# Second attention's sums in split f32r passes, in a two-attention and mixture-of-experts block on 8 cores of a Trainium2 chip

## The chip, the cores and the metric

The kernel runs on the 8 cores of one Trainium2 chip. Each core works alone on 4 of the 32 images. The metric is the device time of the slowest core in microseconds (us). The profile that is shown is one execution, taken on core 0; its times count from the core's first instruction.

## What is computed

An image has 128 channels and 1024 positions (tokens). All is float32.

```
x = x + proj(softmax(q k^T / sqrt(C)) v)      # q, k, v from group_norm(x); attention over the 1024 positions
t = tokens(x)                                 # 1024 x 128
xn = ln(t);  c = xn / |xn|
t = t + softmax((c c^T)^2) @ xn               # the second attention: "gram", "exp1", "context"
y = ln(t)
t = t + shared_ffn(y) + routed_ffn(y)         # silu(gate) * up, down; 8 experts of 64, the best 2 per token
```

## The kernel before

**Tiles.** An image's 1024 tokens are T = 8 tiles of 128; a half (k) is 512 columns, 4 tiles, one PSUM bank. There are three PSUM slots of two banks each, and two more banks, `total`, in which the long sums are made (`SUMS`, in order of their use). `USES` is the written-out order in which the steps take the three slots in turn: a step may fill its slot when the step three places before it has been read.

**Passes.** Products whose operands were split into a high part (f32r, the operand rounded) and a low part (the rest) are made in three f32r passes: hi x hi, hi x lo, lo x hi. This is so for the queries, the scores, the gram tiles, the gates and ups. `three_wide` does it for a 128x1024 tile: six matmuls of 512 columns. Others are plain float32 products, which the profile shows as two records each: the first attention's sum `attend` (L894), the second's sum `context_tile` (L939), the values (L867), `down` (L989, L993) and all transposes (L904, L912, L919, L950).

**First attention of an image n.** `queries` (L814 to L816) gives u; ACT makes `u_hi` (`query_hi`, L620), DVE `u_lo` (`query_lo`, L1327). For each tile t: `scores(n, t)` (L820 to L823), `row_max` on DVE (L1261), `exp0` on ACT (L554) into `e0`. The exponentials must be turned before `attend(n, t)`. For image 0 PE does it: `turn_weights(t)`, 8 transposes (L904), and ACT's `read_turned(t)` copies them to `e0T`. For images 1 to 3 DVE turns blocks of 32x32 (`transpose_blocks`, L1269) into the double buffer `blocks`, and 16 DMAs per pair of tiles (`move_blocks(n, r, a)`, 4 DMAs each, L347 on SP's queue, some on ACT's) put the blocks in place in `e0T`. `read_attended`, `turn_attended` and `add_attended` bring the sum to tokens.

**Second attention.** `ln1_stats_half`, `ln1_variance` (DVE), `ln1_powers` (POOL), `cosine_tokens` (DVE), `turn_cosine` (PE), `cosine_hi` (ACT) and `cosine_lo` (DVE) make the normed tokens. `normed1_half` makes `x1`. For each tile: `gram(n, t)` (three_wide), then `exp1(n, t)` on ACT: Square out of PSUM (L578) and Exp in place (L580) in `e1[:, t]`, and `context_tile(n, t)`: 8 products with `e1[:, t, tile(i)]` as weights and `x1`'s tile moving, 128x128 each, so that the sum comes out with tokens on the partitions. `add_context` (L1302) adds it to the tokens, and layer norm, router, shared expert, experts, `weigh` (L454 on POOL, L1347 on DVE) and `down` follow.

**Order.** Each of the five engines has its program written out as one list over all four images; the lists interleave the images and are what sets the order. Engines meet at semaphores alone. SP's list holds loads, block moves, the spread of the combine weights and the stores, one queue in order.

## Time and profile before

| | |
|---|---|
| runs shown | 358.2, 378.9, 406.24 us (median 378.9) |
| the profiled execution | 357.35 us; spans of the cores 354.6 to 355.6 us |
| core 0's span | 355.6 us, granted TensorE clock 0.990 |
| PE, DVE, ACT, POOL busy | 343.2, 226.8, 180.0, 59.2 us |
| DMA | 29.02 MB; 160 issues of block moves on SP, 32 on ACT |

PE is TensorE's matmuls, PEld its weight loads, which lie beside them. Matmuls are pipelined: a matmul's own duration (some 390 ns for 512 columns) is longer than its distance to the next; what a tile costs is read from the distances in the chain. Idle time of an engine that is not the bound costs nothing.

### The profile page before, as it was taken

How to read it: one execution, taken by the hardware profiler on the slowest of the kernel's cores; microseconds unless marked ns; L12 is line 12 of the kernel's file. 1: busy time of each engine (PE TensorE's matmuls, PEld its weight loads, DVE VectorE, ACT ScalarE, POOL GpSimd, SP SyncE). 2: the span in 40 equal slices, each digit the busy share in tenths (PEclk: the TensorE clock that was granted, in tenths of full speed). 3: DMA queues.
4: the chain of work that ended last, by engine and by line, in shares of the span. 5: the costliest groups of instructions: out<-in, count | busy, mean ns of one | idle time of the engine just before them, and what ended most of it. 6: DMA issues, size and time to landing. Idle time of an engine off the chain costs nothing.

```text
span 355.6 us, 6187 instructions; the slowest of 8 cores (354.6 to 355.6 us)
## 1 busy us (share of the span) xinstructions
PE 343.2 (97%) x2301; PEld 308.8 (87%) x2301; DVE 226.8 (64%) x593; ACT 180.0 (51%) x260; POOL 59.2 (17%) x56
## 2 busy tenths in 40 slices
PE   5799999999999999999999999999999999999996
PEld 4679989788898999888899999888899999888785
DVE  2576489988896886757748286645632635578543
ACT  1466762465776515336785312349865767234320
POOL 2300000330205410025120010031300100250050
PEclk9899999999999999999999998999999999999999
DMA  5320105565555352081154535052100000730281
GB/s 148 103 63 2 62 1 132 120 131 132 131 117 130 71 125 45 8 212 24 41 153 91 118 70 125 6 155 83 60 2 0 3 0 2 154 85 31 45 220 65
DMA packets 27630, 29.02 MB, mean 82 GB/s; under 512 B 7184, under 2 KB 20944, under 8 KB 27600
## 3 DMA queue, kind: packets, MB, share of 16 engines
q1 hardware_dynamic: 22912, 24.10, 27.8%
q10 hardware_dynamic: 4688, 4.53, 5.0%
q8 instruction: 18, 0.29, 0.4%
q14 instruction: 12, 0.10, 0.1%
HBM read 13.80 MB, written 2.23 MB: 45 GB/s over the span
## 4 chain that ended last, share of the span: by engine, by line
PE 86%; SPq 4%; DVE 3%; DMA 3%; ACT 2%; issue 1%; ACTq 1%; DVEq 0%
PE total L939 16%; PE total L894 13%; PE slot L820 8%; PE slot L821 8%; PE total L993 8%; PE slot L823 8%; PE slot L814 5%; PE slot L816 5%; PE slot L815 5%; SPq L347 4%; PE total L989 2%; DMA proj_b_rows<-in_L_conv_proj_b 2%; PE slot L904 2%; PE slot L961 1%; PE slot L963 1%; PE slot L867 1%
## 5 line engine op out<-in xcount | busy, mean ns | idle before, releaser
L894 PE MATMUL total<-e0T,values 128*128 128x128 f32 x512 | 62.9, 280 | 1.0 <-ACT values L534 0.5
L894 PEld LDWEIGHTS total<-e0T,values 128*128 128x128 f32 x512 | 61.2, 195 | 2.8 <-issue 0.8
L939 PEld LDWEIGHTS total<-x,e 128*128 128x128 f32 x512 | 59.7, 192 | 1.1
L939 PE MATMUL total<-x,e 128*128 128x128 f32 x512 | 60.2, 275 | 0.0
L1261 DVE TENSOR_REDUCE negmax<-slot 128x1 f32<-128x1024 f32 x32 | 38.9, 1221 | 18.9 <-PE slot L823 18.2
L554 ACT ACTIVATE e<-slot,negmax 128x1024 f32<-128x1024 f32 x32 | 35.6, 1113 | 25.3 <-DVE negmax L1261 16.0
L578 ACT ACTIVATE e<-slot 128x1024 f32<-128x1024 f32 x32 | 32.6, 1018 | 22.0 <-PE slot L823 21.0
L604 ACT ACTIVATE silu<-slot 128x512 f32<-128x512 f32 x32 | 19.2, 599 | 38.1 <-PE slot L816 35.9
L454 POOL TENSOR_TENSOR e0T<-e0T 128x512 f32<-128x512 f32 x16 | 21.4, 1359 | 101.2 <-DMA e0T<-combine_scratch 100.9
L580 ACT ACTIVATE e<-e 128x1024 f32<-128x1024 f32 x32 | 33.9, 1060 | 0.9
L1340 DVE TENSOR_TENSOR e0T<-silu,slot 128x512 f32<-128x512 f32 x32 | 21.9, 684 | 19.0 <-ACT silu L604 18.8
L1269 DVE STREAM_TRANSPOSE blocks<-e 128x1024 f32<-128x1024 f32 x24 | 29.5, 1233 | 5.3 <-DMA e0T<-blocks 4.2
L993 PE MATMUL total<-routed_down,e0T 128*128 128x128 f32 x256 | 32.4, 278 | 0.0
L993 PEld LDWEIGHTS total<-routed_down,e0T 128*128 128x128 f32 x256 | 30.6, 191 | 1.6
L820 PE MATMUL slot<-h_hi,u_hi 128*128 128x512 f32 x64 | 26.5, 415 | 1.1 <-DVE u_lo L1327 0.7
L821 PE MATMUL slot<-h_lo,u_hi 128*128 128x512 f32 x64 | 25.1, 392 | 0.0
L481 POOL TENSOR_TENSOR ln_pow<-ln_base,exponents 128x16 f32<-128x16 f32 x4 | 11.6, 2909 | 52.0 <-DVE ln_base L1504 52.0
L820 PE MATMUL slot<-cos_hi 128*128 128x512 f32 x48 | 20.0, 418 | 0.0
L823 PE MATMUL slot<-h_hi,u_lo 128*128 128x512 f32 x64 | 19.8, 391 | 0.0
L821 PE MATMUL slot<-cos_lo,cos_hi 128*128 128x512 f32 x48 | 18.8, 393 | 0.0
L461 POOL TENSOR_TENSOR imageT<-imageT,vp_bias_rows 128x1024 f32<-128x1024 f32 x4 | 9.6, 2396 | 44.9 <-DMA imageT<-in_x_tokens 41.4
L1302 DVE SCALAR_TENSOR_TENSOR tokens<-total,e_rrows,tokens 128x128 f32<-128x128 f32 x32 | 8.7, 343 | 12.0 <-PE total L939 12.0
(175 smaller groups left out, 594.5 us busy)
## 6 DMA issues: line engine op xcount, KB each, us to landing
e0T<-blocks SPq DMA_DIRECT2D x160, 64.0 KB, 2.0
e0T<-combine_scratch SPq DMA_DIRECT2D x24, 256.0 KB, 6.5
image<-in_x SPq DMA_DIRECT2D x8, 256.0 KB, 3.9
imageT<-in_x_tokens SPq DMA_DIRECT2D x4, 512.0 KB, 4.5
e0T<-blocks ACTq DMA_DIRECT2D x32, 64.0 KB, 2.1
out<-tokens SPq DMA_DIRECT2D x8, 256.0 KB, 2.0
e0T<-combine_scratch ACTq DMA_DIRECT2D x8, 256.0 KB, 4.6
e<-in_L_ffn_W_gate SPq DMA_DIRECT2D x1, 256.0 KB, 4.4
```

What stands on the lines that cost most here:

```text
L554: eng.activation(e0[:, t % 2, :], whole(slot), ACT.Exp, bias=negmax[:, t:t + 1], accum_out=den[:, t:t + 1]).then_inc(slot_read[slot], 1)
L578: eng.activation(e1[:, t, :], whole(slot), ACT.Square).then_inc(slot_read[slot], 1)
L580: eng.activation(e1[:, t, :], e1[:, t, :], ACT.Exp, accum_out=e1_rows[:, n % 2, t:t + 1])\
L820: eng.matmul(slots[slot][:, k, :], a_hi, b_hi[:, cols(k)], start=True, stop=False)
L821: eng.matmul(slots[slot][:, k, :], a_hi, b_lo[:, cols(k)], start=False, stop=False)
L823: last = eng.matmul(slots[slot][:, k, :], a_lo, b_hi[:, cols(k)], start=False, stop=True)
L894: last = eng.matmul(total[k][:, tile(j)].rearrange("p (a j) -> p a j", a=QUADS), values[:, m, :], exps[:, m], start=(m == 0), stop=(m == T ...
L939: last = eng.matmul(total[k][:, tile(j)], e1[:, t, tile(i)], x1[n % 2][:, t, :], start=(t == 0 and j == 0), stop=(t == T - 1 and j == TK - ...
L993: last = eng.matmul(total[k][:, tile(j)], hidden[:, q, tile(k * TK + j)], routed_down[:, q, :], start=False, stop=(q == Q - 1 and j == TK ...
L1261: eng.tensor_reduce(negmax[:, t:t + 1], whole(slot), AX.X, ALU.max, negate=True).then_inc(max_done, 1)
L1269: eng.transpose(blocks[:, pair % 2, :, half, :].rearrange("p c (m j) -> p m c j", j=32), e0[:, t % 2, :].rearrange("p (m c i) -> p m c i", ...
L1340: eng.tensor_tensor(hidden[:, q, cols(k)], silu[:, slot, :], slots[slot][:, 1, :], ALU.mult)\
```

## The change

1. `context_tile` of images 0 to 2 (`WIDE`) is made in three split passes with `x1`'s tile as weights and 512 columns of the exponentials moving, as `three_wide` does. The sum comes out with channels on the partitions, so `read_context` (ACT, both banks), `turn_context` (PE, 8 transposes, a slot of its own in `USES`) are new, and `add_context` reads the slot. The parts are made by `e1_high` (ACT copy), `e1_low` (DVE subtraction), `x1_high` (DVE), `x1_low` (POOL). Image 3 keeps the old form.
2. `e1` shrinks from 8 tiles to a ring of 3, beside rings of 4 for `e1_hi` and `e1_lo`; `x1` from 2 buffers to 1.
3. Image 0's tiles 4 to 7 are turned as those of the other images (8 moves more), tiles 0 to 3 by PE as before.
4. u of image 0 is made by halves; scores(0, 0) wait for the first half alone.
5. `split_weight` moves from DVE to POOL, h_lo of image 1 from DVE to POOL, some moves and spreads between SP and ACT.
6. All five lists, `USES` and the loads at the start get new orders. The DMA scratch is set to 1024.

```diff
+TURNED_FIRST = 4
+RING = 4
+RAW = 3
+WIDE = (0, 1, 2)
...
         def moved(n, r):
-            return PAIRS * (n - 1) + r
+            return PAIRS * n + r - TURNED_FIRST // 2
...
             load_image(0)
+            load_tokens(0)
             load_group()
-            load_tokens(0)
             load_image(1)
             load_experts()
+            move_blocks(0, 2, 3)
+            move_blocks(0, 2, 2)
             load_image(2)
...
+            move_blocks(0, 2, 0)
+            move_blocks(0, 3, 2)
+            move_blocks(0, 3, 1)
+            move_blocks(0, 3, 3)
+            move_blocks(0, 3, 0)
+            for i in range(0, 4):
+                move_blocks(1, 0, i)
...
+            def x1_low(n):
+                eng.wait_ge(x1_hi_done, WIDE.index(n) + 1)
+                eng.tensor_tensor(x1_lo[:, :, :], x1[:, :, :], x1_hi[:, :, :].bitcast(F32), ALU.subtract)\
+                   .then_inc(x1_lo_done, 1)
...
+            def read_context(n, k):
+                wait_turned(eng, "context", n)
+                eng.wait_ge(total_filled[k], SUM_PLACE["context", n] + 1)
+                copy(by_channel[:, cols(k)], total[k][:, :]).then_inc(total_read[k], 1)
...
+                if i >= RAW:
+                    if (i - RAW) // T in WIDE:
+                        wait_split(eng, LOW, e1_lo_done, *TILES[i - RAW])
+                    else:
+                        wait_context(eng, *TILES[i - RAW])
...
+            def e1_high(n, t):
+                i = T * n + t
+                if i >= RING and (i - RING) // T in WIDE:
+                    wait_context(eng, *divmod(i - RING, T))
+                eng.wait_ge(e1_done, i + 1)
+                copy(e1_hi[:, i % RING, :], e1[:, i % RAW, :]).then_inc(e1_hi_done["ACT"], 1)
...
+                wait_split(eng, LOW, e1_lo_done, n, t)
+                hi, lo = e1_hi[:, i % RING, :], e1_lo[:, i % RING, :]
+                for k in range(K):
+                    eng.matmul(total[k][:, :], x1_hi[:, t, :], hi[:, cols(k)], start=(t == 0), stop=False)
+                    eng.matmul(total[k][:, :], x1_hi[:, t, :], lo[:, cols(k)], start=False, stop=False)
+                for k in range(K):
+                    last = eng.matmul(total[k][:, :], x1_lo[:, t, :], hi[:, cols(k)], start=False, stop=(t == T - 1))
...
+            def turn_context(n, k):
+                eng.wait_ge(total_read[k], SUM_PLACE["context", n] + 1)
+                slot = fill(n, "context")
+                for j in range(TK):
+                    t = k * TK + j
+                    last = eng.transpose(slots[slot][:, k, tile(j)], by_channel[:, tile(t)], ident[:, :])
+                last.then_inc(context_turned if k == 0 else slot_filled[slot], 1)
...
             fold_queries()
-            fold_values()
             warm_up(2)
             warm_up(1)
+            fold_values()
             queries(0)
+            scores(0, 0)
+            scores(0, 1)
             project_values(0)
-            for i in range(0, 3):
-                scores(0, i)
             turn_weights(0)
+            group_means(1)
+            scores(0, 2)
+            turn_weights(1)
             scores(0, 3)
...
+            def e1_low(n, t):
+                i = T * n + t
+                wait_split(eng, HIGH, e1_hi_done, n, t)
+                if i >= RING and (i - RING) // T in WIDE:
+                    wait_context(eng, *divmod(i - RING, T))
+                eng.tensor_tensor(e1_lo[:, i % RING, :], e1[:, i % RAW, :], e1_hi[:, i % RING, :].bitcast(F32),
+                                  ALU.subtract)\
+                   .then_inc(e1_lo_done["DVE"], 1)
+
+            def x1_high(n):
+                eng.wait_ge(normed1_done, K * (n + 1))
+                eng.tensor_copy(x1_hi[:, :, :], x1[:, :, :]).then_inc(x1_hi_done, 1)
```

The new order of DVE's list over the first stretch, from the first row_max to the last e1_low of image 0, holds 24 row_max, 18 transpose_blocks, 8 e1_low and one x1_high. PE's list ends this stretch with `scores(2, 7)`, `context_tile(0, 3)` to `context_tile(0, 7)`, and goes on with turn_context(0, 0), turn_cosine(1, 0), turn_context(0, 1) and attend(2, 0) to attend(2, 4).

## Rows read from the trace of the kernel before

**Rows 1.** The page, span and busy time of each engine.
```profile
span 355.6 us, 6187 instructions; the slowest of 8 cores (354.6 to 355.6 us)
PE 343.2 (97%) x2301; PEld 308.8 (87%) x2301; DVE 226.8 (64%) x593; ACT 180.0 (51%) x260; POOL 59.2 (17%) x56
```
**Rows 2.** Waits of PE: who waited for whom; us in total, times, longest.
```profile
PE total L1001 <- POOL group_mean L446: 3.3, 1, 3.3
PE slot L961 <- DVE x_lo L1321: 1.2, 2, 0.6
```
**Rows 3.** Busy time by stretch: PE, PEld, DVE, ACT, POOL; granted clock, DMA share, GB/s.
```profile
17.40:124.30 106.90, 105.53 (x715) 95.03 (x716) 84.20 (x188) 64.34 (x94) 17.71 (x11) 1.00 0.39 91
124.30:355.60 231.30, 226.42 (x1531) 203.48 (x1529) 135.57 (x387) 110.55 (x159) 36.19 (x23) 0.99 0.30 74
```
**Rows 4.** The chain of waits: start us, us, what; PE's pieces.
```profile
35.15 0.87 PE slot L904 x8
118.99 5.36 PE total L939 x48
176.68 0.45 PE slot L823 x2
178.04 0.45 PE slot L823 x2
179.42 0.46 PE slot L823 x2
209.35 0.44 PE slot L919 x4
```
**Rows 5.** Timeline of the start: start us, us, instruction, idle before it.
```profile
10.08 0.16 DVE L1460 TENSOR_TENSOR gn_scale<-gn_rstd,gnw 128x1 f32<-128x1 f32 x1 [0.69 <-POOL gn_rstd L475]
...
13.93 0.45 PE L814 MATMUL slot<-h_hi,qk_hi 128*128 128x512 f32 x1
14.90 1.11 ACT L620 ACTIVATE u_hi<-slot,qk_bias 128x1024 fp32r<-128x1024 f32 x1 [2.72 <-PE slot L816]
16.05 1.28 DVE L1327 SCALAR_TENSOR_TENSOR u_lo<-slot,qk_bias,u_hi 128x1024 fp32r<-128x1024 f32 x1 [2.67 <-ACT u_hi L620]
17.39 0.50 PE L820 MATMUL slot<-h_hi,u_hi 128*128 128x512 f32 x1 [0.74 <-DVE u_lo L1327]
```
**Rows 6.** Groups of DVE by form: xcount, busy us, mean ns, idle before.
```profile
L1269 DVE STREAM_TRANSPOSE blocks<-e 128x1024 f32<-128x1024 f32 x24 | 29.5, 1233 | 5.3 <-DMA e0T<-blocks 4.2 <-ACT e L554 1.0
L1476 DVE TENSOR_TENSOR h_lo<-h_full,h_hi 128x512 fp32r<-128x512 f32 x4 | 2.6, 689 | 0.2 <-ACT h_hi L614 0.2
L1251 DVE CAST up_hi<-e 128x512 fp32r<-128x512 f32 x1 | 0.9, 915 | 0.0
L1251 DVE CAST gate_hi<-e 128x512 fp32r<-128x512 f32 x1 | 0.4, 385 | 0.0
```
**Rows 7.** Groups of ACT by form.
```profile
L580 ACT ACTIVATE e<-e 128x1024 f32<-128x1024 f32 x32 | 33.9, 1060 | 0.9
L534 ACT ACTIVATE e0T<-slot 128x1024 f32<-128x1024 f32 x8 | 8.2, 1022 | 1.7 <-PE slot L904 1.7
L534 ACT ACTIVATE attended<-total 128x512 f32<-128x512 f32 x8 | 4.8, 596 | 8.5 <-PE total L894 5.5 <-issue 3.0
```
**Rows 8.** The chain of waits: SP's issues of block moves, and their landing.
```profile
59.71 0.60 SPq L347
...
76.03 0.60 SPq L347
76.67 2.28 DMA e0T<-blocks
```
**Rows 9.** L1347's instructions, ns min/median/max; then the timeline around 160 us.
```profile
L1347 DVE TENSOR_TENSOR e0T<-e0T x16: 648/685/1380, 157.7 to 348.7; 128x512 f32<-128x512 f32 x16
160.09 2.99 POOL L454 TENSOR_TENSOR e0T<-e0T 128x512 f32<-128x512 f32 x2 [1.97 <-DMA e0T<-combine_scratch]
160.56 1.38 DVE L1347 TENSOR_TENSOR e0T<-e0T 128x512 f32<-128x512 f32 x1
```

More of the change, by code:

```diff
@@ L65 @@
 SUM_PLACE = {use: i for i, use in enumerate(SUMS)}
+TURNED = [(name, n) for name, n in SUMS if name == "attended" or name == "context" and n in WIDE]
 def place(n, *use):
@@ L615, in h_high, with query_hi @@
                    .then_inc(h_hi_done, len(halves))
-            def query_hi(n):
+            def query_hi(n, *halves):
                 slot, before = place(n, "query")
-                eng.wait_ge(slot_filled[slot], before + 1)
-                eng.activation(u_hi[:, :], whole(slot), ACT.Identity, bias=qk_bias[:, 0:1]).then_inc(u_hi_done, 1)
+                part = slice(halves[0] * CHUNK, (halves[-1] + 1) * CHUNK)
+                if n == 0 and halves == (0,):
+                    eng.wait_ge(first_query_half, 1)
+                else:
+                    eng.wait_ge(slot_filled[slot], before + 1)
+                eng.activation(u_hi[:, part], whole(slot)[:, part], ACT.Identity, bias=qk_bias[:, 0:1])\
+                   .then_inc(u_hi_done, len(halves))
             def read_values(n):
@@ L701, in _ @@
             exp0(1, 7)
-            query_hi(2)
+            query_hi(2, 0, 1)
             exp1(0, 0)
-            move_blocks(1, 3, 1)
+            exp1(0, 1)
+            e1_high(0, 0)
+            exp0(2, 0)
+            exp0(2, 1)
+            e1_high(0, 1)
+            exp0(2, 2)
             read_attended(1, 0)
-            for i in range(0, 3):
-                exp0(2, i)
-            exp1(0, 1)
+            exp1(0, 2)
+            e1_high(0, 2)
             exp0(2, 3)
-            exp1(0, 2)
+            exp1(0, 3)
@@ new lines, in _ @@
+            gate_silu(0, 1, 0)
+            spread_load(0, 1, 1)
+            exp1(1, 1)
+            exp0(3, 0)
+            gate_silu(0, 1, 1)
+            gate_silu(0, 1, 2)
+            e1_high(1, 1)
+            gate_silu(0, 1, 3)
+            exp1(1, 2)
+            exp0(3, 1)
+            exp1(1, 3)
+            exp0(3, 2)
+            e1_high(1, 2)
+            e1_high(1, 3)
+            exp0(3, 3)
+            exp1(1, 4)
+            exp1(1, 5)
+            e1_high(1, 4)
+            exp1(1, 6)
@@ L767, in _ @@
-            gate_silu(1, 1, 0)
-            spread_load(1, 1, 1)
-            exp1(2, 0)
-            gate_silu(1, 1, 1)
-            gate_silu(1, 1, 2)
-            exp1(2, 1)
-            gate_silu(1, 1, 3)
-            for i in range(2, 7):
-                exp1(2, i)
+            exp1(2, 3)
+            for i in range(0, 4):
+                gate_silu(1, 1, i)
+            e1_high(2, 3)
+            exp1(2, 4)
+            exp1(2, 5)
+            e1_high(2, 4)
+            exp1(2, 6)
+            e1_high(2, 5)
@@ L776, in _ @@
+            e1_high(2, 6)
+            exp1(2, 7)
+            e1_high(2, 7)
             cosine_hi(3, 0)
             cosine_hi(3, 1)
-            exp1(2, 7)
+            read_context(2, 0)
+            read_context(2, 1)
             for i in range(0, 4):
@@ L1210, in _ @@
             down(2, 0, 3)
+            down(2, 1, 0)
             shared(3)
[L1212 removed]
+            for i in range(1, 4):
                 down(2, 1, i)
@@ L1646, in _ @@
             ln2_variance(0)
-            query_lo(3)
+            transpose_blocks(2, 6)
+            transpose_blocks(2, 7)
             normalise2(0)
-            normed1_half(1, 0)
+            divide(2, 0)
+            h_exact(3)
             normed2_lo(0)
```

822 lines of the change are left out of this document (459 added, 363 removed).

## The prediction

> **What bounds the kernel now.** I read the page's busy times first, then the waits of TensorE, two stretches of the busy times by stretch, the chain of waits, and last the groups of VectorE and ScalarE. TensorE (PE) is busy 343.2 of 355.6 us [rows 1], and the idle time in front of its instructions is small and known by name: 3.3 us before the first constants exist, and afterwards pieces of half a microsecond such as the router's wait for x2_lo [rows 2]. The reader is to see a kernel in which a microsecond of PE work taken out is a microsecond gained, as long as nobody else becomes late. Who could become late is in [rows 3]: from 17.4 us (first scores) to 124.3 us (last context tile of image 0) PE is busy 105.5 of 106.9 us and VectorE (DVE) already 84.2, against 135.6 of 231.3 us in the rest. ScalarE (ACT) has 64.3 in the first stretch. So the saving is PE's, and the danger is DVE in the first third.
>
> **PE work removed and added.** A context tile of the old form is 8 fp32 products of 128x128, and three of them in a row take 5.36 us, so 1.79 each [rows 4]. The new form (x1's tile as weights in two parts, the exponentials of 512 columns moving, six passes) has exactly the shape of a scores or gram tile, also two halves of three passes. The last pieces of three gram tiles in a row end at 177.13, 178.49 and 179.88, two tiles in 2.75 us, so one is 1.38 us [rows 4]. That is 0.41 less a tile, 3.3 an image, 9.8 us for three. The sums now come out by channel and must be turned: 8 transposes per image, and four take 0.44 us [rows 4], so 3 x 0.88 = 2.6 us more. turn_weights for tiles 4 to 7 of image 0 falls away: 4 x 0.87 [rows 4] = 3.5 us less. Net 10.7 us of PE work less, of which 3.3 + 3.5 lie in the first stretch and 6.5 - 2.6 = 3.9 behind it.
>
> **The start.** Today scores(0, 0) starts at 17.39, behind a whole-width u_hi of 1.11 us and a whole-width u_lo of 1.28 that follow the second half of the queries [rows 5]; project_values fills most of that wait. In the new order the first half of u_hi and u_lo follows the first half of the queries. Half-width ACT and DVE operations are 0.60 and 0.69 us [rows 6, 7]. The second half's first pass starts at 13.93 [rows 5], so the first half is done about then; 13.95 + 0.60 + 0.69 and two hand-overs of some 0.05 put scores(0, 0) near 15.4, 1.9 us earlier (2.0 by the bare sum). But project_values(0), 1.8 us of PE work, now lies after it and is no longer free cover: it is work inside the stretch. What remains is that it fills the wait for the first exponentials instead. fold_values is moved right ahead of the queries, and load_tokens(0) ahead of load_group. I cost both at nothing: the bias of the projection and the tokens have to land by then anyway, and gnw and gnb are wanted only at about 10.1 us [rows 5]. If the 512 KB in front of them hold them back it costs up to 0.5 us.
>
> **The first stretch, new.** PE: 105.5 - 3.3 - 3.5 + 1.8 = 100.5 us of work from first scores to the last context tile of image 0, where 106.9 us pass today. DVE, from the groups: 84.2, plus two more block transposes by then (four of image 0, but two of image 2 are put later), 2 x 1.23; plus eight e1_low, bounded by the two-input subtraction of half the width, 2 x 0.69 = 1.38 and by the transposes of full width, 1.23 [rows 6], for which I take 1.24 as fixed costs are paid once: 9.9; plus x1_high, between 2 x 0.385 and 2 x 0.915 [rows 6], taken as 0.8; less split_weight (3.8, now POOL's), h_lo of image 1 (1.4, POOL's), h_exact(3) and cosine_tokens(1) (3.9, now behind the stretch). Sum 89.5 of about 100 us. Today it is 84.2 of 106.9, and its waits for PE are the slack; that slack goes from 23 to 11 us.
>
> Following the orders by hand with these durations, the PE waits that I find are: group_means(1) behind channel_moments(1) about 0.8; scores(0, 4) and scores(1, 0) behind exp0 and query_lo(1), which now stands behind four more transposes, 0.3 and 0.9; turn_attended(0, 1), which now has no tile between it and attend(0, 7) and so waits for the copy of 0.60 us [rows 7], 0.6; attend(0, 6) and attend(1, 0) behind the DMAs, 0.4 to 0.6 each. That is 3.5 to 4 us where 1.4 are today. From scores(2, 0) on DVE has no gap at all until e1_low(0, 7), and the context tiles 5 to 7 follow it within half a microsecond. The work of 100.5 plus these waits is 104 to 104.5; the walk itself, which carries bare durations, ends at 103.1. I take 103.5, 3.4 less than today. The other edits there (divide's wait for add_attended, project_values' for h_full, the narrower e1, the smaller DMA scratch) wait for things that are done earlier in the same order, or move nothing: nothing, and under 0.2 us if divide should ever stand alone. bias_tokens(0) now stands behind h_lo of image 1 and three splits on POOL, all of it over some 6 us before add_attended(0, 0) wants it.
>
> **DMA issues.** A block move is 4 issues of 0.60 to 0.64 us, 2.5 us of SP's queue, and lands 2.3 us after its last issue [rows 8]. Eight more moves are added (7 on SP, 1 on ACT), 17.5 us of SP's queue between 33 and 52 us, a time in which SP waits today. Behind them stand image 1's moves: the last one of pair (0, 3) lands about 54 us, attend(0, 6) needs it at 54; image 1's first pair lands about 64, attend(1, 0) wants it at 63. That is the 1 us above, and it is the tightest place of SP. load_image(2) stands behind two moves, and channel_moments(2) wants it 5 us later.
>
> **Later stages.** ACT gets 24 e1_high, between the 1.02 us of a copy out of PSUM and the 1.06 of an SBUF to SBUF pass [rows 7]: 25 us, 6 read_context of 0.60, and loses 4 read_turned of 1.02: 180 + 25 + 3.6 - 4.1 = 204.5 of about 348 us. Table loads don't grow: I count as many changes between Silu and Exp in the new order as in the old. Each context of images 0 to 2 has a new wait: read_context must copy a bank, 0.6 us, before turn_context; one gram or nothing stands between, so 0.4 us each, 1.2 us in all. In image 1's contexts, gram(1, 1) to context(1, 7), I count 45 us of PE work against 40 each of ACT (seven exp1 of some 2.3 us, eight copies, seven exp0, three table loads) and DVE. With both near 90% and in a chain (gram, square, exp, high, low, context), I add 0.8 us. The ring of three raw buffers makes exp1(3, t) wait for context_tile(3, t - 3); followed its tiles come out just in time, so nothing.
>
> **Sum.** 355.6; its earlier start -1.9; first stretch -3.4; PE work behind it -3.9; waits there +2.0; collisions with POOL (next paragraph) +0.5. That is 348.9 us of span, and with the 1.75 us that the profiled execution's time (357.35) has beyond its span, 350.6; rounded, 350.5 us, 1.9% under 357.35. The median of the runs shown is 378.9, and the profiled execution lies near the lowest of them, 358.2. The forecast is for executions like these two; I don't correct it to the median.
>
> **Two SBUF inputs against POOL.** A weigh on DVE takes 0.65 to 0.69 us, but one took 1.38: it started at 160.56 while POOL's own weighs ran from 160.09 [rows 9]. e1_low is of this kind, and x1_low (one of 2.4 us per image) comes onto POOL. In the stretch where DVE has no gap POOL has about 10 of 30 us, so of 8 e1_low some two meet it, at half a POOL operation each, 0.5 to 1.2 us in all: I take 0.5 us for what PE sees. The Trainium skill, page SBUF — State Buffer, section SBUF: two separate sides, states it as an exclusive lock: a VectorE operation with two SBUF inputs and a GpSimd operation that reads SBUF shut each other out for the whole instruction. The row agrees with it. Taken at its full word, every overlap costs up to a whole POOL operation, and the same stretch would lose 4 to 6 us instead of 0.5.
>
> **The rivals.**
> *DVE becomes the bound of the first stretch (chance 0.22).* Its slack is halved and sits in the wrong place. If e1_low is 1.38 (8 x 0.14 = 1.1 us more), x1_high 1.8 (1.0 more), and four collisions cost 1.2 each, DVE is 7 us longer from scores(2, 0) on and PE follows for about 6 of them: 356. The lock that the Trainium skill's page SBUF — State Buffer states would do just this. Against it speaks that the context tiles can be late and attend(2, 0..4), 9 us, needs nothing of DVE.
> *SP's queue and coupling turn it slower (0.10).* The place: pair (0, 2) and (0, 3) of image 0 in front of image 1's moves. If a move costs 3.1 us of the queue instead of 2.5, or load_image(2) waits, each of some 26 moves is 0.6 later, 16 us at the end of image 1's moves, of which the cover there (4 us) comes off: 350.5 + 12 = 362.5, and 3.1 or more takes it above 364.5. The point from which it decides is a move of 2.8 us. Against it: all issues from 59.7 to 76.7 keep 0.60 to 0.64 [rows 8].
> *All waits are covered (0.22).* The new orders hide the turns and the waits as today's hide theirs, and of 10.7 + 1.9 - 1.8 = 10.8 us all but half a microsecond comes out: 347. For it speaks that PE has only 1.4 us of waits in the stretch today despite a chain of the same kind.
> *The forecast, 348 to 353 (0.46).*
>
> **How the numbers follow.** 2% of 357.35 is 7.1 us, so the border is 350.2; a measurement of this kernel can tell about 2% from no change. Faster: all of the third rival and half of the forecast, 0.22 + 0.24 = 0.46. Slower by over 2% (above 364.5): the larger part of the second rival, 0.08. Within 2%: 0.46, the other half of the forecast, the first rival and the rest of the second. The range leaves out the second rival, 0.10, and the lower end of the third and the upper of the first, some 0.08: 345 to 358.
>
> **What would show it.** Right: context tiles of 1.38 us; PE busy about 333 us; scores(0, 0) near 15.4 us; DVE about 89% from there to e1_low(0, 7); PE's waits for e1_lo, DMA and read_context together under 5 us. Wrong: a wait of PE on e1_lo of several microseconds (first rival), an attend of image 0 or 1 waiting for blocks by more than 2 us (second), context tiles at other than the gram tile's time, or PE at its lower clock level in a stretch that is full today (today it is 1.00 in the first stretch and 0.99 in the rest [rows 3]).

## The result, and the profile after

The median of 18 runs is 362.3 us, against 359.5 of the kernel before in as many runs: a ratio of 1.008, with an interval of 1.0052 to 1.0109. So the change makes no difference of 2%, and what it makes is a loss of 0.8%. The forecast was 350.5, range 345 to 358. It started from one execution of 357.35 us, 2.1 us under the median of 359.5, so 2.1 of the 11.8 us between forecast and result lie in that base. Executions in which the cores of one die ran at a lower clock, or that were over 1.5% longer than the shortest of the same kernel, are left out of the ratios and of the means over executions. The profiled execution of the changed kernel took 365.28 us, 3 us more than its median; its slowest core is core 2. The spans of its cores come first.

The cores of the changed kernel, span and mean granted clock:

```profile
core 0: 358.6 us, clock 0.986
core 1: 358.4 us, clock 0.981
core 2: 363.5 us, clock 0.970
...
core 5: 354.2 us, clock 0.985
```

In the profiled execution of the kernel before, all eight lay between 354.6 and 355.6 us [rows 1]. Now they lie between 354.2 and 363.5, and the slowest is the metric. Neither execution is typical. Over 52 other executions of the kernel before, the slowest core lay 2.5 us above the mean of the eight (0.8 to 5.1), not 0.4. Over 16 of the changed kernel it lay 4.0 above (1.7 to 6.8), and the mean span was 356.7 us (355.4 to 358.6), against 355.1 to 357.2 for the kernel before on four chips. The profiled execution is the one of the 16 with the longest mean span, 358.6.

The page of the changed kernel, to be read against [rows 1, 6 to 8]:

```profile
span 363.5 us, 5852 instructions; the slowest of 8 cores (354.2 to 363.5 us)
...
PE 339.9 (94%) x2053; PEld 296.2 (81%) x2053; DVE 261.1 (72%) x613; ACT 201.6 (55%) x287; POOL 75.9 (21%) x71
...
PEclk9699999999969999999999999999999999996999
...
PE 64%; SPq 14%; DVE 11%; DMA 5%; issue 4%; ACT 1%; POOL 0%; DVEq 0%; ACTq 0%
...
L1467 DVE TENSOR_TENSOR e_lo<-e,e_hi 128x1024 fp32r<-128x1024 f32 x24 | 30.8, 1299 | 2.0 <-ACT e_hi L605 2.0
...
L605 ACT ACTIVATE e_hi<-e 128x1024 fp32r<-128x1024 f32 x24 | 25.0, 1053 | 3.3 <-PE total L1083 3.1
...
e0T<-blocks SPq DMA_DIRECT2D x204, 64.0 KB, 2.0
```

PE has 248 records less. PEclk has three slices at 0.6 instead of 0.9, near 14, 104 and 331 us. And the chain that ended last runs for 14% through SP's queue.

Waits of PE in the changed kernel, against [rows 2]:

```profile
PE total L1021 <- DMA e0T<-blocks: 6.3, 5, 2.9
PE slot L970 <- DVE gn_sums L1608: 4.1, 2, 3.5
...
PE slot L942 <- DVE u_lo L1496: 1.2, 2, 0.8
...
PE total L1080 <- DVE e_lo L1467: 0.4, 1, 0.4
```

PE hardly waits for `e_lo`, the work that the split adds to DVE: 0.4 us here, up to 1.1 on other cores. It waits for moved blocks, 6.3 us, of which 5.6 lie in the first stretch and 0.7 at 225 us, and at the start for the group norm's sums.

Busy time by stretch (columns as in [rows 3]): from first scores to attend(2, 0), and two stretches in which the granted clock was low.

```profile
18.47:133.51 115.04, 106.03 (x630) 91.54 (x631) 90.98 (x184) 69.16 (x101) 28.70 (x23) 0.97 0.45 106
...
99.60:106.40 6.80, 6.08 (x28) 6.08 (x29) 4.28 (x7) 0.41 (x2) 0.00 (x0) 0.50 0.47 104
328.30:335.10 6.80, 6.80 (x28) 6.06 (x27) 5.42 (x21) 1.54 (x2) 0.00 (x0) 0.50 0.10 39
```

Before, the clock was 1.00 in the whole first stretch [rows 3]. Now 6.8 us of it lie at 0.50, the level of 1.2 GHz.

**SP's queue.** Issues of SP on the same core, merged (start us, length us, what). First the kernel before, core 0:

```profile
40.15 0.80 SPq L307 DMA_DIRECT2D image<-in_x  x2
52.72 24.55 SPq L347 DMA_DIRECT2D e0T<-blocks  x36
77.31 1.09 SPq L307 DMA_DIRECT2D image<-in_x  x2
80.96 8.48 SPq L347 DMA_DIRECT2D e0T<-blocks  x12
...
92.22 11.15 SPq L347 DMA_DIRECT2D e0T<-blocks  x16
...
104.10 13.84 SPq L347 DMA_DIRECT2D e0T<-blocks  x20
```

The changed kernel, core 2:

```profile
37.23 5.24 SPq L383 DMA_DIRECT2D e0T<-blocks  x8
42.51 1.09 SPq L342 DMA_DIRECT2D image<-in_x  x2
43.64 34.55 SPq L383 DMA_DIRECT2D e0T<-blocks  x48
78.24 0.58 SPq L336 DMA_DIRECT2D imageT<-in_x_tokens  x1
78.92 13.62 SPq L383 DMA_DIRECT2D e0T<-blocks  x20
92.58 1.09 SPq L342 DMA_DIRECT2D image<-in_x  x2
93.77 18.13 SPq L383 DMA_DIRECT2D e0T<-blocks  x28
```

Before, from 40.15 to 117.94 us, the queue is busy for 61.1 of 77.8 us by the sum of its rows (with the two token loads of 0.58 left out above): 16.7 us are free. Up to the last move of image 1 the change puts 9 moves more on it: 7 of image 0, and 2 of image 1, since of image 1's 16 moves ACT issued four before and issues two now. That is 36 issues at 0.65 us (18.13 / 28), 23.4 us, more than was free. In the changed kernel one row begins where the last ends, and from 37 to 119 us the records have a single break of 0.44 us. What that does is in the next two views.

The chain of waits (start us, us, what), and the timeline of PE at the same place:

```profile
97.00 0.60 SPq L383
97.64 0.60 SPq L383
98.28 2.00 DMA e0T<-blocks
100.32 6.75 PE total L1021 x32
```

```profile
93.79 1.84 PE L1021 MATMUL total<-e0T,values 128*128 128x128 f32 x15
...
100.32 6.75 PE L1021 MATMUL total<-e0T,values 128*128 128x128 f32 x32 [2.87 <-DMA e0T<-blocks]
```

The last pair of image 1 lands 2.87 us late for attend(1, 6). Then the price is paid a second time: the clock stands at 0.50 from 99.6 to 106.4, and the next 32 records take 6.75 us where 15 took 1.84 just before, that is some 3.9 for 32. A wait of 2.9 us costs nearly 6 on this core. On six of the eight cores a low stretch lies at this place, of 3.4 us on five and 6.8 on this one. On the other two, cores 1 and 4, the clock stayed at 1.00 behind waits of 2.3 and 3.1 us, so the length of the wait does not decide it alone.

### The profile page after: what moved, and what is told of

It reads as the page before. It is cut to its first block, busy times and chain, and to the rows that moved or that the text cites. A ratio compares the mean times of both kernels' runs of the same rounds, so it can differ in the third digit from the quotient of the medians.

```text
span 363.5 us, 5852 instructions; the slowest of 8 cores (354.2 to 363.5 us)
## 1 busy us (share of the span) xinstructions
PE 339.9 (94%) x2053; PEld 296.2 (81%) x2053; DVE 261.1 (72%) x613; ACT 201.6 (55%) x287; POOL 75.9 (21%) x71
## 4 chain that ended last, share of the span: by engine, by line
PE 64%; SPq 14%; DVE 11%; DMA 5%; issue 4%; ACT 1%; POOL 0%; DVEq 0%; ACTq 0%
SPq L383 13%; PE total L1144 8%; PE total L1021 7%; PE slot L942 6%; PE slot L943 6%; PE slot L945 6%; PE total L1070 4%; PE slot L936 4%; PE slot L937 3%; PE slot L938 3%; PE total L1080 3%; PE total L1081 3%; PE total L1083 3%; PE total L1140 2%; DMA image<-in_x 2%
## 5 line engine op out<-in xcount | busy, mean ns | idle before, releaser
L1021 PE MATMUL total<-e0T,values 128*128 128x128 f32 x512 | 63.7, 284 | 6.3 <-DMA e0T<-blocks 6.3
L1021 PEld LDWEIGHTS total<-e0T,values 128*128 128x128 f32 x512 | 62.2, 200 | 8.6 <-DMA e0T<-blocks 5.6
L1400 DVE TENSOR_REDUCE negmax<-slot 128x1 f32<-128x1024 f32 x32 | 38.8, 1214 | 10.4 <-PE slot L945 10.1
L1408 DVE STREAM_TRANSPOSE blocks<-e 128x1024 f32<-128x1024 f32 x28 | 34.1, 1230 | 4.4 <-DMA e0T<-blocks 3.5
L1144 PE MATMUL total<-routed_down,e0T 128*128 128x128 f32 x256 | 33.8, 287 | 0.0
L1144 PEld LDWEIGHTS total<-routed_down,e0T 128*128 128x128 f32 x256 | 31.7, 198 | 1.7 <-issue 0.2
L1467 DVE TENSOR_TENSOR e_lo<-e,e_hi 128x1024 fp32r<-128x1024 f32 x24 | 30.8, 1299 | 2.0 <-ACT e_hi L605 2.0
L605 ACT ACTIVATE e_hi<-e 128x1024 fp32r<-128x1024 f32 x24 | 25.0, 1053 | 3.3 <-PE total L1083 3.1
L1080 PE MATMUL total<-e_hi,x_hi 128*128 128x512 f32 x48 | 19.2, 399 | 0.4 <-DVE e_lo L1467 0.4
L1081 PE MATMUL total<-e_lo,x_hi 128*128 128x512 f32 x48 | 18.8, 392 | 0.0
L605 ACT ACTIVATE by_channel<-total 128x512 f32<-128x512 f32 x14 | 8.0, 593 | 16.9 <-PE total L1021 12.8
```

The source lines that it names most:

```text
L605: return eng.activation(dst, src, ACT.Copy)
L1021: last = eng.matmul(total[k][:, tile(j)].rearrange("p (a j) -> p a j", a=QUADS), values[:, m, :], exps[:, m], start=(m == 0), stop=(m == T ...
L1144: last = eng.matmul(total[k][:, tile(j)], hidden[:, q, tile(k * TK + j)], routed_down[:, q, :], start=False, stop=(q == Q - 1 and j == TK ...
L1400: eng.tensor_reduce(negmax[:, t:t + 1], whole(slot), AX.X, ALU.max, negate=True).then_inc(max_done, 1)
L1408: eng.transpose(blocks[:, pair % 2, :, half, :].rearrange("p c (m j) -> p m c j", j=32), e0[:, t % 2, :].rearrange("p (m c i) -> p m c i", ...
```

## The whole kernel in four terms

From the traces of all eight cores I take, per core, the idle time in front of PE's instructions, the clock's loss ((1 - granted clock) x length of each stretch below 1), and what is left of the span, which is PE's work at full clock. Means over the cores, us:

| | before | changed | moves2 | three_mended | no_split |
|---|---|---|---|---|---|
| first scores to image 0's last context tile | 107.1 | 110.8 | 105.5 | 106.0 | |
| of it idle / clock's loss | 1.4 / 0.0 | 7.7 / 1.5 | 4.2 / 0.1 | 4.1 / 0.5 | |
| span, mean | 355.2 | 358.6 | 352.5 | 351.6 | 365.2 |
| of it idle / clock's loss | 9.0 / 2.6 | 17.6 / 5.9 | 14.8 / 4.2 | 14.8 / 2.4 | 18.1 / 6.0 |
| work at full clock | 343.6 | 335.1 | 333.5 | 334.4 | 341.1 |
| span, slowest core | 355.6 | 363.5 | 355.7 | 355.0 | 371.6 |

(The last three columns are experiments, below.) The work fell by 8.5 us, the idle time grew by 8.6 and the clock's loss by 3.3. In the last line, the slowest core lay 0.4 us above the mean and now lies 4.9 above it. These are single executions. Over all executions the change adds about 0.5 us to the mean span (356.2 to 356.7) and 1.5 us to the distance of the slowest core from it (2.5 to 4.0), so the table makes the loss larger than it is. It shows where PE's time went; what a version is worth is read from the ratios.

## The experiments

Four reasons were possible after the comparison. SP's queue: it is full, and PE waits for the blocks. The split: it doesn't pay what its tiles promise. The start: the tokens' load holds up the image. The clock: orders and waits lower it more often. Each gets runs in which it alone is changed, and then the repairs are put together. Every ratio is to the kernel before, with runs of it on the same chip; its medians there were 359.0 to 361.9 us, so versions are best compared by their ratios.

**The split alone.** Everything of the change but the split: WIDE empty, eight raw tiles of e1 as before, no e1_high, e1_low, x1_high, x1_low, read_context and turn_context.

```diff
-RAW = 3
-WIDE = (0, 1, 2)
+RAW = 8
+WIDE = ()
```

> The changed kernel with its first part alone undone: all four contexts in float32 with the exponentials as weights, no read_context, turn_context, e1_high, e1_low, x1_high, x1_low, the ring of raw tiles 8 long again; all else as changed. PE has 9.8 - 2.6 = 7.2 us more work, DVE 31 us and ACT 28 us less. Theory by the prediction's sum (PE is the bound, the split costs only about 1 us of waits): 6 us slower than the changed kernel, 368. Rival (the loads on DVE and ACT give the saving back as waits): same or faster than the changed kernel, 360 to 362. If the first stretch is bound by SP's queue, its contexts' 3.3 us sit partly in SP's shadow only before attend(1, 7), and context(0) comes after it, so this gives no third case.

Measured: 373.96 us, ratio to the kernel before 1.0436 (1.0389 to 1.0483). The split is worth 11.6 us in medians, 8.1 in the slowest core and 6.6 in the mean span of the profiled executions, and 10.0 in the mean span over all executions (366.7 to 356.7). Of work it is 6.0 us, where the forecast had 9.8 - 2.6 = 7.2. So in time the split pays at least about what was forecast; why it pays more than its work was not taken apart. The other parts, which were forecast to gain, cost 4.4% without it. The orders were written for the split, so a part of this may come from running them without it.

```profile
PE total L986 <- DMA e0T<-blocks: 5.1, 4, 2.7
```

The wait for blocks is there without the split too (3.6 to 5.7 us over the cores), so it belongs to the moves.

**The load order at the start.** load_group() ahead of load_tokens(0), as before.

```diff
-            load_tokens(0)
             load_group()
+            load_tokens(0)
```

> The changed kernel with one part undone: load_group stands again ahead of load_tokens(0) in SP's list. Theory A (the 512 KB of tokens, issued 1.7 us into the run right behind the image, hold back the image's second half on some of the cores): the second bn_stats starts between 5.3 and 7.0 us on all eight cores, as before the change, where it is 5.3 to 9.6 now; scores(0, 0) starts at 13.9 to 15.3 us on all; the slowest core gains 2 to 3 us, 359.5 instead of 362.3. Rival (the spread of the landings has another cause, such as the eight cores' loads of the same weights): still 3 to 4 us between the first and the last core, and no gain, 362.

Measured: 362.8 us, 1.0135 (1.0071 to 1.0198). The second half of the first image is in VectorE's hands at 5.3 to 7.4 us on all cores, where it was 5.3 to 9.6 in the changed kernel, and scores(0, 0) starts at 13.8 to 16.3 us where it was 14.0 to 18.5: 1.5 us earlier in the mean. The stretch from there to attend(2, 0) is 112.9 us in the mean, 112.7 in the changed kernel, so the earlier start is kept up to there. In the profiled executions the mean span is 2.0 us shorter, but over all executions it is 357.1 us against 356.7, and the time is no shorter: the slowest core (360.6 us) had started early, at 14.9, and lost 8.5 us to the clock in three stretches. The start is not what makes the changed kernel slow.

**The order near 320 us.** shared(3) one product earlier:

```diff
-            down(2, 1, 0)
             shared(3)
-            for i in range(1, 4):
+            for i in range(0, 4):
```

> The changed kernel with shared(3) ahead of down(2, 1, 0), as before the change. All eight cores show TensorE at its lower clock level for 6.8 us from 320 to 323 us on, in the stretch from down(2, 0, 3) to down(2, 1, 3); before the change two of eight show it, for 3.4 us. Theory C (one more down of 128-column float32 products ahead of the first 512-column f32r passes keeps the activity low for longer after the wait and the router's 16-column products): the low stretch is 3.4 us or gone on most cores, 1.7 to 3.4 us less, 359.5. Rival (it falls where it falls in time, not by what is ordered there): still 6.8 us low, same time, 362.

and right behind route(3):

```diff
             route(3)
+            shared(3)
             down(2, 0, 3)
-            down(2, 1, 0)
-            shared(3)
-            for i in range(1, 4):
+            for i in range(0, 4):
```

> The changed kernel with shared(3) issued right behind route(3), ahead of down(2,0,3) and down(2,1,0), as near to the order of the kernel before as its data lets it be. Theory A (order of wide and narrow products near 320 us sets how long the clock stays low there): the low stretch, 6.8 us on all eight cores of the changed kernel and 3.4 us on six cores with shared(3) one product earlier, is 3.4 us or none on all cores, and the time is 358.5 to 361 us. Theory B (the two lengths come from chance or from where the stretch starts): both lengths are seen, and the time is that of the changed kernel, 361 to 363.5 us.

Busy time of 316 to 340 us, core 1 of the changed kernel and then of shared_next:

```profile
316.00:340.00 24.00, 22.90 (x125) 19.58 (x123) 12.67 (x31) 7.79 (x11) 1.26 (x2) 0.86 0.15 46
```

```profile
316.00:340.00 24.00, 23.66 (x136) 20.03 (x136) 13.78 (x33) 7.01 (x11) 4.99 (x4) 0.93 0.44 111
```

In the changed kernel the clock is at 0.50 for 6.8 us behind the router's 16-column products on all eight cores (mean 0.86 of the 24 us). With shared(3) ahead of one of the down products it is 3.4 us on six cores and none on two, with shared(3) ahead of both, again 3.4 on six and none on two. So the order does set it. The time hardly shows it: 361.3 us, 1.0053 (1.0019 to 1.0087), and 362.4, 1.0069 (1.0036 to 1.0102), neither told apart from 1.008. 1.7 us is less than the other things that decide which core is last; in shared_first one core had no loss to the clock at all and a span of 349.6 us, while the slowest had 360.0.

**SP's queue relieved, first try.** Five of SP's moves are issued by ACT: (0, 3, 1), (0, 3, 3), (1, 0, 2), (1, 2, 1) and (1, 3, 1). The last stands so in ACT's list:

```diff
             exp0(1, 7)
+            move_blocks(1, 3, 1)
             query_hi(2, 0, 1)
```

> The changed kernel with five block moves, (0, 3, 1), (0, 3, 3), (1, 0, 2), (1, 2, 1), (1, 3, 1), taken from SP's queue to places in ACT's list where ACT's queue has nothing to issue. Theory B (SP's queue, which issues without a pause from 33 to 109 us at 0.67 us an issue, is what PE waits for in image 0's and 1's sums): 20 issues, 13 us, leave it; PE's waits for e0T<-blocks fall from 4 to 6 us to under 1.5; the clock's fall near 96 us goes with the wait of 2.4 to 2.9 us ahead of it (1.7 us); in all 5 us, 357. Rival 1 (DVE is the bound of this stretch and hides behind SP): the waits turn into waits on e_lo or negmax and at most 2 us come out, 360. Rival 2 (the moves hold up ACT, and exp0 comes late): no gain, 362.

Measured: 362.4 us, 1.0109 (1.0066 to 1.0151). Waits of PE on its slowest core:

```profile
PE slot L944 <- DVE u_lo L1498: 4.7, 3, 3.6
PE slot L972 <- DVE gn_sums L1610: 3.3, 2, 2.7
```

The waits for blocks are mostly gone (0 to 1.7 us over the cores) and a wait of 3.6 us for u_lo of image 2 stands in their place: (1, 3, 1) has to wait for the last transpose of image 1, and ACT's query_hi(2) waits behind it. The low clock moved with the wait: it is gone near 97 us and stands at 81 to 90 us on seven of the eight cores. A move that waits holds up everything behind it on ACT, as it does on SP, and on ACT more hangs on it.

**The same, placed rightly.** (1, 3, 1) back on SP, (1, 2, 3) on ACT in its place:

```diff
-            move_blocks(0, 3, 1)
-            move_blocks(0, 3, 3)
...
-            for i in range(0, 4):
-                move_blocks(1, 0, i)
+            move_blocks(1, 0, 0)
+            move_blocks(1, 0, 1)
+            move_blocks(1, 0, 3)
...
-            move_blocks(1, 2, 3)
-            move_blocks(1, 2, 1)
...
+            move_blocks(0, 3, 1)
...
```

> The changed kernel with five of SyncE's moves issued by ScalarE, with other places than in the run before: moves (0,3,1), (0,3,3), (1,0,2), (1,2,1) and (1,2,3), so that (1,3,1) no longer stands ahead of anything ScalarE owes TensorE. Theory A (the queue): waits for blocks under 2 us and the wait of 3.6 us for u_lo of the third image gone, so the stretch from scores(0,0) to attend(2,0) falls by 2 to 3 us, and the time is 357 to 360 us. Theory B (the clock elsewhere decides the slowest core): the waits go, the time stays at 360.5 to 363 us, and the core with the least time at the lower clock is 8 us or more shorter than the slowest.

Measured: 357.7 us, 0.9924 (0.9896 to 0.9952), faster than the kernel before, and 1.6% faster than the changed one by the two ratios. Its chain and its waits of PE (core 0):

```profile
PE 79%; DVE 11%; DMA 3%; issue 2%; ACT 2%; ACTq 1%; SPq 1%; POOL 0%; DVEq 0%
```

```profile
PE total L1023 <- DMA e0T<-blocks: 0.5, 1, 0.5
```

SPq falls from 14% of the chain to 1, the wait for blocks from 3.6 to 6.5 us over the cores to 0.3 to 0.7, and the low clock near 97 us is gone on all eight cores. The stretch of the forecast is 105.5 us, and the mean span over all executions is 352.2 us, 4.5 less. Five moves, 20 issues of 0.6 us, on another queue: this is the cause of the larger part of the miss, shown by taking it away. The forecast was a ratio of 0.981, the changed kernel has 1.008 and this version 0.992, which is 1.6 of the 2.7%. The Trainium skill, page Perfetto Trace Analysis, section DMA Optimizations, says that balancing DMAs over the engines that can issue them may help where descriptor generation is the limit and not the data. The run agrees: in the changed kernel the DMA engines were busy 0.45 of the stretch, while SP's queue had no pause from 37 to 119 us.

**Image 0 turned by PE again.** TURNED_FIRST = 8: the eight new moves and DVE's four transposes go, 32 transposes of PE and their copies come back.

```diff
-TURNED_FIRST = 4
+TURNED_FIRST = 8
...
             scores(0, 6)
+            turn_weights(4)
             scores(0, 7)
             attend(0, 0)
+            turn_weights(5)
...
-            transpose_blocks(0, 4)
...
-            move_blocks(0, 2, 3)
...
```

> The changed kernel with all eight tiles of the first image's weights turned by TensorE, as the kernel before did; the four by VectorE and DMAs are gone, with 8 moves (28 issues of SyncE's and 4 of ScalarE's), and 32 transposes and their copies are back. What the split and the new orders do is kept. Theory A (SyncE's queue is what takes back the split's gain: it never idles from 33 to 114 us, and 7 moves less at 2.66 us free 18.6 us of it): TensorE's waits of 3.7 to 6.5 us for moved blocks fall under 1 us, its work rises by 4 x 0.87 = 3.5 us, and with the stretches at the lower clock that followed those waits gone too the time is 355 to 359 us. Theory B (the new orders' other waits and the lower clock at places that have nothing to do with the moves are what takes it back): the waits for blocks fall, the work rises by 3.5 us, and the time is 361 to 365 us.

Measured: 361.1 us, 1.0037 (1.0013 to 1.0062). Theory A had the waits for blocks under 1 us; they are 1.0 to 3.1, and the time is at the lower end of theory B's. Image 1's moves still come late: two more of them stand on SP, and the new orders want them earlier. In the profiled executions the mean span is 355.9 us, 2.7 under the changed kernel's, with 2.2 more of work, 3.5 less idle and 1.4 less lost to the clock; over all executions it is 356.0 against 356.7. Of the 3.5 us that turning by DMAs takes from PE, nothing was left as long as SP's queue was full. With three repairs of orders on top (the loads at the start and shared(3) as above, and these):

```diff
 (SP)
             spread_load(3, 0, 1)
+            spread_load(3, 1, 0)
+            spread_load(3, 1, 1)
 (ACT)
-            spread_load(3, 1, 0)
...
-            spread_load(3, 1, 1)
```

> The split without what was added around it: all of the first image's weights turned by TensorE, load_tokens(0) behind load_group(), shared(3) behind route(3), and the loads (3,1,0) and (3,1,1) of the combining rows on SyncE's queue as in the kernel before. Theory A (split good by 10 to 12 us of TensorE's work; the moves, the start and the tail took it back): 351 to 355 us, faster than the kernel before by 1 to 2%. Theory B (the new orders' waits between the images and the clock remain whatever is mended): 357 to 361 us, no faster than the kernel before.

Measured: 359.3 us, 0.9966 (0.9942 to 0.9991). That is what theory B expected; with five moves on another queue instead, moves2 lies lower.

**Repairs on top of moves2.** First one at a time, the order of shared(3) and the order of the loads:

> moves2 with shared(3) behind route(3) and nothing else. It tells what the order near 320 us is worth with the queue free. Theory A (the low stretch of 6.8 us becomes one of 3.4 us on every core): 1.7 us less than moves2, 355.5 to 356.5 us. Theory B (no effect on the slowest core): 357 to 358.5 us.

> moves2 with load_tokens(0) behind load_group() and nothing else, as in the kernel before. With SyncE's queue full (run loads_back) the earlier start of scores(0,0) on four to five cores brought nothing by attend(2,0). Theory A (the full queue ate it): here the mean stretch from scores(0,0) to attend(2,0) stays at moves2's 107.4 us while scores(0,0) starts 1 to 2 us earlier on the late cores, and the ratio to the kernel before is 0.985 to 0.990. Theory B (the start is no part of what sets the slowest core): ratio 0.990 to 0.996, as moves2.

Measured: 357.2 us, 0.988 (0.9848 to 0.9911), and 356.7 us, 0.9878 (0.9848 to 0.9907). The stretch from scores(0, 0) to attend(2, 0) has 107.8 us (107.4 in moves2) while scores(0, 0) starts 1.0 us earlier in the mean. But theory A said that the full queue had eaten the earlier start, and the means of loads_back show that it had not, so that part of it falls. The mean span of moves2_loads is 353.0 us in the profiled execution and 351.4 over all, moves2's are 352.5 and 352.2, and the intervals of both runs touch that of moves2: what one such repair is worth alone stays open. In moves2_shared the low stretch near 320 us is 3.4 us on four cores and gone on the others, as its theory A said, but a clock of 0.81 took 1.2 to 2.9 us elsewhere (last section), and the time is theory B's.

Then all together, first with two more edits, the combining rows' loads on SP as above and

```diff
-            turn_attended(0, 1)
             project_values(1)
+            turn_attended(0, 1)
```

> The changed kernel with the five moves on ScalarE as in the run before (moves2), and four orders mended: load_tokens(0) behind load_group(), shared(3) behind route(3), the loads (3,1,0) and (3,1,1) on SyncE's queue, and project_values(1) ahead of turn_attended(0,1). Theory A (once SyncE's queue is no longer full, an earlier start is kept, where it was lost with the queue full): against moves2 at 357.7 us the slow starts of 17 to 17.9 us on four cores go (1 to 2 us of the slowest core), the low stretch near 320 us halves (1.7 us), and turn_attended's wait of 0.69 us has work ahead of it: 353 to 355.5 us, ratio to the kernel before 0.979 to 0.986. Theory B (the clock gives and takes at other places, whatever is saved ahead): 356.5 to 358.5 us, as moves2.

and then without those two:

> moves2 with load_tokens(0) behind load_group() and shared(3) behind route(3). It is the run mended without its change of the loads (3,1,0) and (3,1,1) and without project_values(1) ahead of turn_attended(0,1), after which group_means(2) waited 1.3 us for VectorE. Theory A (the three repairs add up): waits between scores(0,0) and attend(2,0) of 4.8 us in the mean as in moves2, low clock near 320 us of 3.4 us at most, ratio 0.982 to 0.987. Theory B (repairs don't add, the clock takes back at 40 and 90 us what is saved): ratio 0.986 to 0.991 with stretches below full clock near 40 or 90 us on most cores.

Measured: 356.5 us, 0.9861 (0.9829 to 0.9894), and 355.5 us, 0.9826 (0.9791 to 0.9862). In the first, group_means(2) waits 1.3 us for DVE behind the moved project_values, more than the 0.7 us that the edit should cover. Its clock is also lower in other places (last section), by 3.4 us in the mean, so what the two edits cost is not known. The second is the best version of the study: 1.7% faster than the kernel before (the interval, 1.4 to 2.1%, leaves open whether it is 2%), 2.5% faster than the changed one, and near the forecast's ratio of 0.981. Its cores:

```profile
core 5: 347.2 us, clock 1.000
core 6: 355.0 us, clock 0.990
```

The core whose clock stayed full needs 347.2 us, 1.7 less than the forecast's span of 348.9. The slowest needs 7.8 more. It lost 3.4 to the clock, and one of its waits is not on the list of core 5:

```profile
PE total L1146 <- POOL e0T L495: 2.3, 3, 1.6
```

## Why the prediction was wrong

- **PE work.** Nearly right. Context tiles in the timeline of the changed kernel, the first pass of each:

```profile
124.54 0.39 PE L1080 MATMUL total<-e_hi,x_hi 128*128 128x512 f32 x1
...
125.93 0.39 PE L1080 MATMUL total<-e_hi,x_hi 128*128 128x512 f32 x1
...
127.29 0.43 PE L1080 MATMUL total<-e_hi,x_hi 128*128 128x512 f32 x1
...
128.72 0.39 PE L1080 MATMUL total<-e_hi,x_hi 128*128 128x512 f32 x1
```

  From tile to tile that is 1.39, 1.36 and 1.43 us, against a forecast of 1.38. Net work was to fall by 10.7 us and fell by 8.5, by 9.2 to 10.1 in the versions with the queue free (table). In the first stretch it was to be 100.5 us and is 101.6. PE's busy time was to be about 333 us and is 339.9 on the slowest core, which lost 10.8 us to the clock.
- **DMA issues. This is the step that failed.** It priced the added moves at 17.5 us of SP's queue, covered by "a time in which SP waits today", and the tightest place, attend(0, 6) and attend(1, 0), at 1 us. Three things were wrong in it. The count: nine moves were added up to the end of image 1's, not seven, since two of image 1's go from ACT to SP. The price: some issues take 0.8 to 2.1 us and not 0.6, so a move costs 2.74 us in the mean over image 0's and 1's moves on the eight cores (2.75 in the kernel before), not the 2.5 of [rows 8]. The cover, above all: the free time of the queue was never added up. On core 0 of the kernel before, the queue is busy for 34.9 us of the 56.4 from 33 us to the last issue for image 1 at 89.4 (rows under SP's queue). Nine moves of 2.74 us add 24.7, so 59.6 us of issues stand against 56.4 of time, and the new orders want the blocks earlier still. The changed kernel's core 0 issued from 32.8 to 93.8 us. There the dates of the forecast held at first: attend(0, 6) waits 0.5 us, as forecast. Then the lateness adds up: 0.9 us at 65 us, 0.8 at 72 and 2.9 at 95, where image 1's last pair is due and where the forecast has no wait at all. Over the cores PE's wait for blocks came out at 3.6 to 6.5 us (4.8 in the mean in the first stretch), and moves2 took 5.3 us out of the stretch.
- **The rival on SP's queue** named this mechanism, but gave it 0.10 and made it hang on a move of 2.8 us. A move costs the same before and after, 2.75 us, and the queue was full all the same. The condition was wrong: what decides is the sum of issues against the time they have, not the price of one. That its 362.5 us lies near the measured 362.3 is luck: it had 12 us of lateness at this place, and the waits for blocks with the clock behind them make 6.3 us there in the mean.
- **Waits of the hand walk.** Right once the queue is free: 3.5 to 4 us forecast, 4.2 in moves2. I took 103.5 us for the stretch where work and waits gave 104 to 104.5; moves2 has 105.5. The changed kernel's 110.8 are the 104.5 and, on top, 3.7 us of waits, 1.5 of clock and 1.1 of work.
- **The start.** load_tokens(0) ahead of load_group() was costed at nothing to 0.5 us. The mean start came 1.0 us earlier and not 1.9, and on four cores the image's second half arrived at 8.5 to 9.6 us. On the slowest core:

```profile
9.56 0.69 DVE L1600 BATCH_NORM_STATS2 gn_stats<-image 128x6 f32<-128x512 f32 x1 [3.32 <-DMA image<-in_x]
```

  on core 0 of the same execution:

```profile
5.85 0.69 DVE L1600 BATCH_NORM_STATS2 gn_stats<-image 128x6 f32<-128x512 f32 x1 [1.06 <-DMA image<-in_x]
```

  I looked at gnw and gnb, which are wanted late, and not at the image half in front of them, which is still under way when the 512 KB are issued; and I looked at one core of eight. The order does it: with the tokens first, the latest core has the half at 8.8 to 9.8 us in eight profiled executions, and with them put back at 7.1 to 8.3 in five.
- **The clock.** It was named as what would make the forecast wrong, and was given no chance. In the profiled executions it costs 3.3 us more in the mean, 1.5 of it in the first stretch, most of that behind the wait for blocks near 97 us, and 2.3 from attend(3, 0) to the last combining rows, where the order of wide and narrow products sets it (near 320 us); at the start it costs 0.7 less.
- **The slowest of eight.** The sum was made for one core and taken for the maximum of eight. In the profiled execution of the kernel before, the slowest core was 0.4 us above the mean, so this could not be seen there. Over all executions the distance is 2.5 us before and 4.0 in the changed kernel: 1.5 us that no term of the sum stood for, beside the 2.1 us by which the base was under the median.
- **DVE the bound of the first stretch.** Rightly put below the forecast: e1_low has a minimum of 1172 ns and a median of 1216 against the 1.24 us taken, and PE waits 0.4 us for it. The sum for DVE has a slip: its terms make 88.3 us and not 89.5. DVE is busy 91.0 of 115.0 us up to attend(2, 0), 79% and not 89%, as the stretch was longer. Collisions with POOL exist:

```profile
L1467 DVE TENSOR_TENSOR e_lo<-e,e_hi x24: 1172/1216/2291, 92.2 to 274.7; 128x1024 fp32r<-128x1024 f32 x24
```

  The mean of 1299 ns is 83 over the median, so they cost DVE 24 x 0.083 = 2.0 us in all 24. Two instructions make up all of it, 2291 ns at 170.4 us and 2283 at 207.2, and both started while a POOL instruction was under way. In the first stretch none was over 1225 ns on this core. Three of the eight met a POOL instruction there; two of them had started first, and the third started 0.04 us before POOL was done. The Trainium skill, page SBUF — State Buffer, section SBUF: two separate sides, states an exclusive lock that the operation that starts first holds, and the two long ones agree with it. The 4 to 6 us estimated for the lock at its full word did not come, because the e1_low of that stretch did not start behind POOL's work, and not because the lock was shown to be weaker.
- **Later stages.** The waits there were put at +2.0 us; from attend(2, 0) on the mean idle time grew by 1.5.

## What to carry to other kernels

Where a change adds DMAs to an in-order queue, add up that queue's busy time between the dates that bound it, before and after: an added sum near its free time is a new bound, however cheap one issue is. A wait of 2 to 3 us of TensorE can cost 1.7 to 3.4 us more at the lower clock, as it did on six of eight cores here, so give it a price. Count what is late on each core, since the slowest of eight is the time, and take base and spread from many executions and not from the profiled one. A fast part can hide behind a bad one: undo each part alone before you judge the whole.

## What the runs showed of the hardware that was not expected

A third clock level. In mended and moves2_shared, which ran in one batch on the same chip, stretches of 3.3 to 15.2 us show a granted clock of 0.81 on all eight cores. Busy time by stretch in mended, core 6:

```profile
39.60:54.80 15.20, 14.67 (x87) 13.32 (x86) 12.37 (x24) 5.79 (x9) 5.48 (x6) 0.81 0.64 157
54.80:91.30 36.50, 33.88 (x221) 29.87 (x221) 30.34 (x66) 20.41 (x32) 9.84 (x6) 1.00 0.56 134
91.30:106.50 15.20, 15.20 (x93) 14.01 (x93) 12.61 (x27) 11.72 (x17) 1.78 (x1) 0.81 0.43 96
```

A score's passes stand 0.26 us apart there, and 0.23 at full clock (45.16, 45.43, 45.69 in the timeline):

```profile
45.16 0.43 PE L942 MATMUL slot<-h_hi,u_hi 128*128 128x512 f32 x1
45.43 0.43 PE L943 MATMUL slot<-h_lo,u_hi 128*128 128x512 f32 x1
45.69 0.43 PE L942 MATMUL slot<-h_hi,u_hi 128*128 128x512 f32 x1
```

The Trainium skill, page TensorE: Matmul & The Clock Gate, section Seeing it yourself, tells of a peak-current limit that takes a whole die to 13/16 of the clock once three of its cores run dense matmuls. 0.81 is that level. These traces show it on some cores of a die and not on others: from 45 to 54 us, by each core's own time, cores 6 and 7 had 0.81 and cores 4 and 5 had 1.00; from 98 to 104 us all of cores 4 to 7 had it. In mended it costs 3.4 us in the mean of the cores. No other run shows it, three_mended neither, so whether the version or the chip of those two runs brings it was not told apart.

A load that is issued later can hold up one that was issued before it. In the changed kernel the 512 KB of tokens are issued right behind the two halves of the first image (256 KB each), where gnw and gnb stood in between before. The second half is then in VectorE's hands at 5.3 to 9.6 us over the cores, with the tokens put back at 5.3 to 7.4 us in loads_back (up to 8.3 in moves2_loads).
